# Edge logits of a graph attention layer: the order of three loads, and where index lists are copied

### What is the reference?

```python
xp = jnp.einsum('ni,hio->hno', x, Wh)
a_src = jnp.einsum('hno,ho->hn', xp, att_src)
a_dst = jnp.einsum('hno,ho->hn', xp, att_dst)
e = a_src[:, src] + a_dst[:, dst]
e = jnp.where(e > 0, e, NEG_SLOPE * e)
alpha = jax.vmap(lambda l: _segment_softmax(l, dst, N))(e)
msgs = xp[:, src]
out_h = jax.vmap(lambda a, m: jax.ops.segment_sum(a[:, None] * m, dst, num_segments=N))(alpha, msgs)
```

### What does the change do?

SyncE loads the low and high parts first and the destination rows second. The slot of the destination rows counts as free after ScalarE's first pass over them instead of its second. SyncE no longer loads the index lists: GpSimd copies the four columns from `srcE` to `ix` itself, behind the wait on the gathers that read the slot last, and waits for its own copy before it gathers.

```diff
                     @block.sync
                     def _(sp):
                         def load(n, s):
-                            reused(sp, dst_onehots[s], n * 2, n)
-                            units = bass.ds((n * S + s) * CU, CU)
-                            sp.dma_start(dlb[:, s], dlb_d[units, :].rearrange("u e -> (u e)").partition_broadcast(P)).then_inc(dst_rows_in[s], 16)
                             units = bass.ds((n * S + s) * CU, VT // 2)
                             reused(sp, onehots[s], n * 2, n)
                             sp.dma_start(lob[:, s], lob_d[units, :].rearrange("u e -> (u e)").partition_broadcast(P)).then_inc(rows_in[s], 16)
                             sp.dma_start(hib[:, s], hib_d[units, :].rearrange("u e -> (u e)").partition_broadcast(P)).then_inc(rows_in[s], 16)
-                            reused(sp, gathered[s], n * (16 * (CT - VT)), n)
-                            sp.dma_start(ix[:, s], srcE[:, bass.ds((n * S + s) * CT + VT, CT - VT)]).then_inc(ix_in[s], 16)
+                            reused(sp, dst_onehots[s], n * 2 - 1, n)
+                            units = bass.ds((n * S + s) * CU, CU)
+                            sp.dma_start(dlb[:, s], dlb_d[units, :].rearrange("u e -> (u e)").partition_broadcast(P)).then_inc(dst_rows_in[s], 16)
                         pipeline(sp, S, CHUNKS, [(0, load)])
...
                         def gather(n, s):
-                            pool.wait_ge(ix_in[s], n * 16 + 16)
+                            reused(pool, gathered[s], n * (16 * (CT - VT)), n)
+                            nc.gpsimd.tensor_copy(ix[:, s], srcE[:, bass.ds((n * S + s) * CT + VT, CT - VT)]).then_inc(ix_in[s], 1)
+                            pool.wait_ge(ix_in[s], n + 1)
                             reused(pool, kept[s], n, n)
```

### Where does the old version spend its time?

One profiled execution on the slowest core, in us unless ns is written; L12 is line 12 of the kernel. 1 busy time (PEld: TensorE's weight loads), 2 busy tenths in 40 slices (PEclk: granted clock), 3 DMA queues, 4 the chain that ended last, 5 costly groups with the idle time before them and its releaser, 6 DMA issues. The chain is left out here.

```text
span 2900.7 us, 64696 instructions
## 1 busy us (share of the span) xinstructions
PE 2440.3 (84%) x16588; PEld 1975.7 (68%) x16589; DVE 1886.1 (65%) x4501; ACT 1306.1 (45%) x3100; POOL 1627.3 (56%) x1671
## 2 busy tenths in 40 slices
PE   3957878779878888888888888869999984999998
PEld 3957777734468888888888888845555543777776
DVE  4646777683388777777777777758777764333332
ACT  1326666511335555555555555524444432444444
POOL 2326566421157777777777777711344335666665
PEclk9999999989889999999999999989999997999999
DMA  4847666547357777777777777744455523986775
GB/s 127 221 127 211 204 216 212 153 113 160 98 148 205 201 203 200 202 202 204 202 202 203 203 200 203 201 149 145 120 152 125 147 83 94 217 155 115 129 132 99
DMA packets 312510, 484.59 MB, mean 167 GB/s; under 512 B 147808, under 2 KB 162192, under 8 KB 312387
## 3 DMA queue, kind: packets, MB, share of 16 engines
q0 software_dynamic: 107280, 287.55, 39.6%
q1 hardware_dynamic: 174784, 156.08, 20.3%
q10 hardware_dynamic: 30342, 39.70, 3.9%
HBM read 404.31 MB, written 83.31 MB: 168 GB/s over the span
## 5 line engine op out<-in xcount | busy, mean ns | idle before, releaser
L903 POOL DMA_INDIRECT g<-xp_d,ix x832 | 828.5, 996 | 255.4 <-issue 207.7
L987 PE MATMUL psO<-g,wh 128*128 x5568 | 716.5, 280 | 0.0
L987 PEld LDWEIGHTS psO<-g,wh 128*128 128x128 f32 x5568 | 680.5, 196 | 0.0
L983 PE MATMUL psO<-first,onehot 128*128 128x137 f32 x1856 | 322.6, 297 | 175.3 <-ACT first L969 169.2
L969 ACT ACTIVATE first<-g,first 128x128 f32 x928 | 319.5, 391 | 315.7 <-SPq L885 311.7
L965 ACT ACTIVATE wh<-onehot,first 128x128 f32<-128x128 f32 x928 | 316.4, 388 | 205.8 <-DVE onehot L930 113.1
L983 PEld LDWEIGHTS psO<-first,onehot 128*128 128x128 f32 x1856 | 256.5, 196 | 211.2 <-ACT first L969 191.4
L933 DVE TENSOR_TENSOR wh<-onehot,first 128x512 f32<-128x512 f32 x464 | 321.6, 693 | 48.2
L606 PE MATMUL psV<-t,loT 128*128 128x196 bf16 x2088 | 264.7, 259 | 77.9 <-DVE acc L578 60.6
L950 DVE TENSOR_TENSOR acc<-acc,psO 128x265 f32 x464 | 197.9, 426 | 187.5 <-PE psO L987 171.0
L541 POOL DMA_INDIRECT gs<-as_d,ixC x232 | 221.8, 956 | 148.9 <-DMA ixC<-srcE 86.3
(11 more groups left out here) (274 smaller groups left out, 3634.1 us busy)
## 6 DMA issues: line engine op xcount, KB each, us to landing
x10E<-dlb_d SPq DMA_DIRECT2D x58, 512.0 KB
lob<-lob_d SPq DMA_DIRECT2D x58, 384.0 KB
hib<-hib_d SPq DMA_DIRECT2D x58, 384.0 KB
g<-xp_d,ix POOLq DMA_INDIRECT x832, 3.7
xT_d<-xT ACTq DMA_DIRECT2D x49, 256.0 KB, 4.7
x10E<-xT_d POOLq DMA_DIRECT2D x49, 256.0 KB
xp_d<-x10E ACTq DMA_DIRECT2D x49, 256.0 KB, 3.7
xpF<-xp_d SPq DMA_DIRECT2D x49, 256.0 KB
```

The source lines that it names most:

```text
L903: pool.indirect_dma_start(g[:, s, k].rearrange("p h o -> p (h o)"), None, xp_d, bass.IndirectOffsetOnAxis(ap=ix[:, s, k:k + 1], axis=0)).t ...
L983: nc.tensor.matmul(psO[:, s % 4, 0, 0:HD + 9], onehot[:, w, k], first[:, w, k], start=(k == 0), stop=(k == UT - 1))
L987: last = nc.tensor.matmul(psO[:, s % 4, bank, at:at + HD], wh[:, w, k, h - 1], g[:, bass.ds(slot_of, 1), k, h].rearrange("p a o -> p (a o) ...
```

### How long did it take before?

| | |
|---|---|
| median of 3 runs | 2907.32 us (2904.15 to 2914.36) |
| profiled execution, its own time | 2902.39 us |
| its span, first to last instruction | 2900.7 us |
| busy in the span: TensorE, VectorE, ScalarE, GpSimd | 84%, 65%, 45%, 56% |
| mean granted TensorE clock | 0.954 |
| loads of the stage, per chunk: `dlb`, `lob`, `hib` | 512, 384, 384 KB |

### Faster or slower?

Run time went down by 0.54%.

The changed kernel takes 2891.35 us (2891.16 to 2894.97, 5 runs) against 2907.32 us: a ratio of 0.9946, interval 0.9933 to 0.9959. It is faster by 0.55%, some 16 us, where 45 us were forecast.

What follows compares the result with a forecast made beforehand. GpSimd was to bound the edge-logits stage at 5.5 us per chunk (3.8 + 1.1 + 0.6), against TensorE's 5.0; saving 0.8 us by 57 chunks, 45 us, gave 2862 us, range 2838 to 2893.

Steps and rivals of the forecast that it cites:

- 45 us were forecast: Edge-logits stage: a saving of 0.8 us per chunk by 57 chunks, with nothing else overlapping the stage.
- no engine filled the stage before: Edge-logits stage, 58 chunks at 6.27 us: per chunk TensorE busy 5.0 us, VectorE 4.4, ScalarE 4.0.
- GpSimd's period: GpSimd's time per edge-logits chunk before, 6.27 us: 3.8 gathers, 1.1 issue gaps, 1.4 waiting for the index list.
- the loads behind SyncE's wait on the gathers: Edge logits: low and high parts, held behind the index load, would load as soon as VectorE frees their slot.
- VectorE's 1.6 us per chunk for the high parts: Edge logits: VectorE's wait for the high parts, 89.5 us in all, should mostly go.
- GpSimd becomes the bound: Edge logits after the change: GpSimd at 5.5 us per chunk, against 5.0 for TensorE.
- GpSimd's chunk takes 5.5 us: Edge logits: 3.8 us gathers, 1.1 issue gaps, and an estimated 0.6 for copy and wait.
- the way to a slower kernel: GpSimd's copy and wait cost over 1.4 us; 2 us per chunk would give 2940 us; slower: chance 0.07.

### Why was the prediction wrong?

The kernel became faster by 16 us; 45 us were forecast. The main cause of the small gain: the change put a new wait into the loop that then binds. GpSimd copies four index columns and must wait for its own copy before it gathers, 1.08 us per chunk (60.1 us in the 55.75 chunks from 210 to 545 us), where the wait for the loaded list had been 1.40 us. With the copy moved to ScalarE and nothing else altered, the kernel took 2847.8 us, 0.9785 of the kernel before, where the change as made gave 0.9946.

- That no engine filled the stage before, and that GpSimd's period was the sum of gathers, issue gaps and the wait for the list: right, 6.3 us by the rows. (One engine's busy and idle time adds up to the period whatever binds, so the sum alone does not show a bound.)
- That the loads behind SyncE's wait on the gathers would come earlier, and that VectorE's 1.6 us per chunk for the high parts would go: right, 89.5 us became 2.8. But taking SyncE's wait on the gathers away was not enough for it: with the copy alone and the old order of loads, SyncE waited for ScalarE's second pass, ahead of the low and high parts, in place of the gathers (206.1 us up to 500 us, where it had been 207.3 up to 560), and 35.2 us of VectorE's wait stayed. And it was worth little by itself: that kernel's ratio was 0.9952, the same within the intervals. In the changed kernel SyncE still waits 192.6 us for ScalarE's first pass, now behind the chunk's low and high parts. The waits are shown below the list.
- That GpSimd becomes the bound, ahead of TensorE: right. With nearly a fifth of TensorE's matmuls left out the kernel took 0.9956 of the time before, no less than with all of them. ScalarE waits in order for the gathers, and TensorE waits for ScalarE. Even with the copy on ScalarE, GpSimd's gathers and issue gaps took 282.3 of 290 us, at 5.30 us a chunk.
- That GpSimd's chunk takes 5.5 us, because the copy and its wait take 0.6: this step failed. It was priced from ScalarE's copy, 0.2 us, and one more issue gap, 0.3, which left 0.1 us for the wait. The copy took 0.27 us in the mean. From its end to the next gather 0.83 us passed, 0.53 more than the usual gap. Copy and wait cost 0.48 us more than the estimate; over 58 chunks that is 28 us, against 29 missing. The other differences nearly cancel, which is luck: each gather took 973 ns in place of 955, 0.07 us a chunk, the issue gaps came to 0.93 in place of 1.08, and 0.12 us of the 6.02 seen lie outside these terms. Nor are the 16 us all from the period, as the forecast had it. In the two traces the period gave 14.3 us (6.27 to 6.02 us, 57.75 chunks), and the stage another 6.4 us because the first gather came 1.8 us after the first load of low parts and no longer 8.2; some of it was lost again behind the stage.
- That the way to a slower kernel was a copy dearer than the round trip it replaces: not reached, but near. 1.08 of the 1.40 us that it had to stay under were used. With the new order of loads alone, and the list still loaded, GpSimd's wait for it was 1.1 us, no more than copy and wait cost.

The waits of the second point, from 210 us to 560 in the kernel before, to 545 in the changed kernel and to 500 with the copy alone, in this order (total us, times, longest us):

```profile
PEld psV L606 <- DVE hiT L572: 61.9, 34, 4.4
SPq L528 <- DMA gs<-as_d,ixC: 207.3, 45, 7.7
...
SPq L526 <- ACT x10E L626: 192.6, 55, 7.3
...
SPq L522 <- ACT x10E L628: 206.1, 49, 8.5
```

The first line is TensorE's wait behind VectorE in the kernel before.

The copy's mean is over its median (192 ns) because 18 of the 58 copies took 0.41 to 0.51 us. One of them and VectorE's instructions beside it, in the changed kernel in order of time:

```profile
309.55 0.61 DVE L571 TENSOR_SCALAR loT<-lob,pcol 128x1536 bf16<-128x1536 bf16 x1
310.07 0.61 DVE L572 TENSOR_SCALAR hiT<-hib,pcol 128x1536 bf16<-128x1536 bf16 x1
```

The copy that began at 310.28 us ended at 310.72, 0.04 us after VectorE's comparison ended (310.07 + 0.61). The copy at 304.34 us, beside a reduction out of PSUM, took 0.19. The Trainium skill, "SBUF — State Buffer", section "Who interferes with whom", says that VectorE's `tensor_scalar` in its two-port modes and GpSimd exclude each other, while `tensor_reduce` on trn2 does not; the trace agrees, though no row shows in which mode the comparisons ran. All 18 slow copies began during one of VectorE's comparisons and ended 0.03 to 0.05 us after it; of the others only one overlapped a comparison, which began in the same instant. It is a small part, 0.08 us a chunk (0.27 less 0.19). With the copy alone and the loads in the old order, 3 of 58 copies met a comparison in this way, and the mean was 0.21 us. The price of the wait on the copy is 0.83 us in place of 0.30, and no run left that wait out. The Trainium skill, "GPSIMD Engine Reference", section "Instruction dispatch", says that an instruction of GpSimd can read stale bytes from partitions which another of its cores wrote in the instruction before, and asks for a wait on that one's semaphore; no run here shows whether a gather would.

### What carries over to other kernels?

Here a DMA was replaced by a copy on the engine that waits for it. That did not take the wait away; it traded the round trip for the copy and for the engine's wait on itself, and both then stood in that engine's own loop. Ask which engine has already waited for what the copy must wait for, and has room: here ScalarE had just waited for the gathers, and its copy of 0.19 us was worth some 47 us more. Price a new instruction from a row of the same engine with its dependency, or give it a range as wide as the term it replaces.

### What did the runs show of the hardware that had not been expected?

With ScalarE copying, the granted TensorE clock was 1.00, the 2.4 GHz level, in every stretch from 207 to 500 us, with TensorE busy 53.6 to 54.8 of 60 us from 260 us on. In the changed kernel it was 0.91 to 0.97 in the stretches, with 50.8 to 52.7 of 60 us busy. With nearly a fifth of the matmuls left out it was 0.84 to 0.91 from 260 us on, with 42.8 to 48.3 us busy. Busy time alone does not order the stretches: in the kernel before 0.97 stood beside 46.8 of 60 us (440 to 500 us). A share between 0.5 and 1 means that part of the stretch ran at the 1.2 GHz level.

In the three traces in which GpSimd copies (the changed kernel, the one with fewer matmuls, the one with the old order of loads), the later phase's gathers, whose code no edit touches, had medians of 957, 957 and 960 ns; in the three without such copies 946, 946 and 949 ns. The stage's own gathers differ by as much: 952, 952 and 955 ns against 944, 944 and 947. From the first to the last of the later phase's gathers 1085.7, 1084.0 and 1087.3 us passed, against 1080.6, 1080.4 and 1082.9. That would take some 4 us back from the stage's gain. At the end of the stage the changed kernel's trace is 17.6 us ahead of the one before (546.7 against 564.3 us), at its end 7.4 us (2893.3 against 2900.7). The cause was not tried, and one trace of each kernel does not settle the size.
